# One block for attention and experts: seven units planned early, 60 chunks and 24 single tiles for 63 chunks and 9 halves

## Chip, cores and metric

The kernel runs on one core of a Trainium2 chip. The metric is the device time of one execution in microseconds. A core has TensorE (PE, with weight loads as PEld), VectorE (DVE), ScalarE (ACT), GpSimd (POOL) and SyncE (SP), which issues most DMAs here. Each engine takes its instructions strictly in the order in which the program writes them, and waits at semaphores.

## What is computed

One transformer layer with normalisation after each half, on 32 sequences of 512 tokens with 256 features; attention has 16 heads of 16, the second half 8 experts of which each token uses 2.

```python
def reference(x, w_qkv, w_proj, b_proj, Wg, W1, W2):
    q, k, v = heads(x @ w_qkv)                       # 16 heads of 16
    attn = softmax(q @ k.T * 16 ** -0.5)
    x = layernorm(x + (attn @ v) @ w_proj + b_proj)
    top_v, top_i = top_k(x @ Wg.T, 2)                # all 16384 tokens
    gates = softmax(top_v)
    # each expert takes its first cap = 5120 tokens, in order
    inp, gate = split(exp_batches @ W1)              # 256 -> 2 x 512
    exp_out = (gelu(inp) * gate) @ W2                # 512 -> 256
    out = segment_sum(gates * exp_out)               # back to the tokens
    return layernorm(x + out)
```

## The kernel before

It has three blocks, and each ends before the next begins: `attention`, `experts` and `final_norm`. x1 (the tokens after the first norm) and a table of rows sorted by expert lie in HBM.

**Attention** runs 35 iterations over the sequences, b = -1 to 33, as a pipeline: iteration b does the scores of sequence b, the values partly of b - 1, projection and norm of b - 1, the routing of b - 2, and loads and splits b + 1. The order on each engine is that of the hand-written lists in `ORDER`; a step is left out where its sequence doesn't exist. Iterations 32 and 33 thus hold only the rest of the last two sequences. PSUM has 7 banks that turn round and one for the values. Routing: `x1T`, `logit`, `logitT` and `place` are small PE rounds, DVE picks the two experts, POOL counts and finds slots, and eight scatters write the rows (256 features and gate numbers, 260 words) to the table (L610).

**The plan.** When all sequences are routed, PE sums the counts (L825), and DVE works out which table rows and which expert each unit of the expert block takes (L1203 to L1273), as numbers that SP reads into registers. There are 72 units: 63 chunks of 512 rows, then 9 half chunks of 256. That is always enough, whatever the routing; units over are computed on blank rows.

**Experts.** For unit n, SP loads 512 (256) rows in four quarters and their gate numbers (L1349, L1351), W1 of the unit's expert (1 MB, L229) and W2 (0.5 MB, L232); rows are three units ahead, W1 has two buffers, W2 one. DVE turns the rows (L1488). ACT casts tokens, W1, W2 and hidden values to float32r (high part), DVE subtracts for the low part (L1494, L1499, L1503, L1513), and each product is three float32r matmuls. PE does `hidden(n, f)` for four quarters f of the hidden features, 12 matmuls each with the tokens moving (L1393), and `output(n)`, 12 matmuls for each tile of 128 tokens with the 256 output features moving (L1407). Its order is hidden(n, 0), hidden(n, 1), output(n - 1), hidden(n, 2), hidden(n, 3); the two PSUM buffers of `hidden` alternate, so a quarter needs the product of the quarter two before:

```python
wait(pe, s_mul, n * FT + (f - 1))
```

ACT does gelu (L1440), DVE the product with the gate half (L1508), ACT scales the output by the gate (L1454), and POOL adds each tile's 128 rows to x1 by an indirect DMA (L1379). DVE's `meta(n)` (L1522 to L1526) prepares gates and row numbers in the middle of unit n, ahead of the products of quarters 2 and 3, and waits until the additions up to unit n - 2 have landed.

**Final norm** reads x1, normalises and writes the output.

Of the kernel before, what the change touches and what calls it, by code (L numbers as in the profile page):

```python
# [140 lines left out]
class Iteration:  # L141
# [36 lines left out]

    def bank(self, turn):
        return (self.b * len(TURNS) + PLACE[turn]) % BANKS  # L180
# [24 lines left out]
ROWS_LOADED = 16 * (QUARTERS + 1)  # L205
W1_LOADED, W2_LOADED = 16 * QUARTERS, 16


class Weights:
# [3 lines left out]
    def __init__(self, stacks, w2_buf, probs, w1, w2, s_raw1, s_raw2):  # L213
# [7 lines left out]
        self.raw1 = raw[:, 0:KT * 2 * FF].rearrange("p (k f) -> p k f", k=KT)  # L221
# [5 lines left out]
    def load_w1(self, engine, e, raw1, par):  # L227
        for a in range(QUARTERS):
            engine.dma_start(raw1[a * BLOCK:(a + 1) * BLOCK], self.w1_rows[e, a]).then_inc(self.s_raw1[par], 16)  # L229
# [5 lines left out]
class Plan:  # L235
# [7 lines left out]

    def __init__(self, sb, n_tokens, cap):
        self.per = cap // SEQ
        self.blank = EXPERTS * self.per
        halves = n_tokens * TOPK // (SEQ // 2) + EXPERTS - 1
        self.whole = (halves - EXPERTS) // 2
        self.n_halves = halves - 2 * self.whole
        self.n_units = self.whole + self.n_halves  # L250
        self.n_chunks = self.whole + (self.n_halves + 1) // 2
        self.numbers = sb("plan_numbers", [P, 2, self.n_units], U32)
        self.expert = sb("plan_expert", [P, self.n_units])

    def rows(self, engine, n):
        last = self.blank if n < self.whole else 2 * self.blank + 1
        return engine.value_load(self.numbers[0:1, 0, n:n + 1], min_val=0, max_val=last)

    def weights(self, engine, n):
        return engine.value_load(self.numbers[0:1, 1, n:n + 1], min_val=0, max_val=EXPERTS - 1)  # L260

    def tiles(self, n):

        return TILES if n < self.whole else TILES // 2
# [5 lines left out]
def attention(nc, x, w_qkv, w_proj, b_proj, w_gate, x1_dram, table, stacks, probs, weights, plan):  # L270


    n_seq = x.shape[0]
    cap = (table.shape[0] - SEQ) // EXPERTS
    per = cap // SEQ
    assert cap % SEQ == 0 and per % 2 == 0 and per <= n_seq - 2
# [5 lines left out]
    with ExitStack() as ctx:  # L282
# [11 lines left out]
        ps = [psum(f"ps{i}", [P, SEQ]) for i in range(BANKS)]  # L294
        ps_pv = psum("ps_pv", [P, SEQ])
# [17 lines left out]
        xs = [sb(f"xs{i}", [P, TILES, DIM]) for i in range(2)]  # L313
# [10 lines left out]
        q_stack, k_stack = stacks[:GROUPS], stacks[GROUPS:]  # L324
# [1377 lines left out]
```

## Time and profile before

| | |
|---|---|
| median of 3 runs | 3201.26 us (3200.75 to 3209.16) |
| the profiled execution | 3209.7 us, its span 3208.0 us |
| PE / DVE / ACT / POOL busy | 92% / 76% / 69% / 55% of the span |
| mean granted TensorE clock | 0.964 of full speed |
| DMA | 435 MB, mean 136 GB/s |

A stage is limited by the engine that is never idle in it; busy shares over the span mix the stages. Matmuls overlap, so their rate is read from start to start and not from durations. In the table of stages the clock is a share of full speed: 1.00 is 2.4 GHz, 0.50 is 1.2 GHz. In the timeline a row can merge several instructions (x2, x4).

### The profile page before, as it was taken

Reading aid. Unit: us, or ns where it says so; the run is one execution under the profiler, and the core shown is the slowest. Engines: PE = TensorE matmul, PEld = TensorE weight load, DVE = VectorE, ACT = ScalarE, POOL = GpSimd, SP = SyncE. Lnnn points to the kernel's source line nnn. Section 1 sums busy time; section 2 is a strip of 40 time slices with the busy share of each in tenths; the row PEclk is TensorE's granted clock in tenths of the full one; section 3 lists DMA queues with packets and bytes.
Section 4 is the critical chain, followed back from the end, with each engine's and each line's share of the span. In section 5 each row is a group of like instructions: output and inputs, shape, how many; then the busy total and the mean of one; then the engine's idle time right before and its main releaser. Section 6 shows DMA issues by size and latency. Waiting matters only on the chain. (4 is left out here: it accounts for less than half of the span.)

```text
span 3208.0 us, 63606 instructions
## 1 busy us (share of the span) xinstructions
PE 2957.3 (92%) x21035; PEld 1917.9 (60%) x21035; DVE 2438.4 (76%) x5268; ACT 2209.6 (69%) x4280; POOL 1768.7 (55%) x2036
## 2 busy tenths in 40 slices
PE   7999999999999999999999948999999999999950
PEld 4454544544444444544444426888888888888850
DVE  6888888888887888887888736766676667666769
ACT  3888888888887888887888735665566556655630
POOL 4567677776776767777677442343334433343334
PEclk8999999999999999999999968999999999999985
DMA  3555555433333333333333228777778777787859
GB/s 116 157 164 174 172 167 173 130 103 87 104 91 88 104 86 106 89 97 95 85 106 90 75 72 156 154 159 163 152 154 159 162 153 153 157 163 150 171 150 339
DMA packets 412529, 435.23 MB, mean 136 GB/s; under 512 B 223016, under 2 KB 313520, under 8 KB 412208
## 3 DMA queue, kind: packets, MB, share of 16 engines
q1 hardware_dynamic: 356144, 346.36, 43.1%
q0 software_dynamic: 51168, 67.68, 9.9%
q10 hardware_dynamic: 4896, 17.17, 1.4%
q8 instruction: 169, 2.77, 0.4%
q14 instruction: 152, 1.25, 0.1%
HBM read 183.93 MB, written 146.15 MB: 103 GB/s over the span
## 5 line engine op out<-in xcount | busy, mean ns | idle before, releaser
L1084 DVE TENSOR_REDUCE peak<-ps 128x1 f32<-128x512 f32 x2048 | 1320.7, 681 | 284.2 <-PE ps L782 278.2
L894 ACT ACTIVATE probs<-ps 128x512 f32<-128x512 f32 x2048 | 1109.6, 620 | 186.9 <-PE ps L792 178.9
L1379 POOL DMA_INDIRECT x<-out,token x270 | 435.1, 1612 | 746.8 <-ACT out L1454 602.2
L792 PE MATMUL ps<-stack 50*128 50x512 f32 x2048 | 730.3, 442 | 5.2 <-DVE peak L1084 2.7
L782 PE MATMUL ps<-stack 48*128 48x512 f32 x2048 | 723.3, 438 | 6.4 <-DVE peak L1084 2.9
L1393 PE MATMUL ps_hid<-x_hi,stack 128*128 128x512 f32 (+1 forms) x2304 | 688.7, 382 | 42.7 <-DVE x_lo L1494 30.0
L782 PEld LDWEIGHTS ps<-stack 48*128 48x128 f32 x2048 | 336.0, 188 | 424.2 <-issue 254.4
L810 PE MATMUL ps_pv<-probs,v 128*17 128x512 f32 x4096 | 544.1, 603 | 1.1 <-ACT probs L894 1.1
L1393 PEld LDWEIGHTS ps_hid<-x_hi,stack 128*128 128x128 f32 x2304 | 420.0, 189 | 131.5 <-issue 44.4
L1393 PE MATMUL ps_hid<-x_lo,stack 128*128 128x512 f32 (+1 forms) x1152 | 439.8, 382 | 0.0
L1508 DVE TENSOR_TENSOR hid<-ps_hid,act_in 128x512 f32<-128x512 f32 (+1 forms) x288 | 188.0, 656 | 320.7 <-ACT act_in L1440 320.6
L1407 PE MATMUL ps_out<-w_buf,h_hi 128*128 128x256 f32 x2160 | 386.7, 281 | 1.9 <-DVE h_lo L1513 1.9
L792 PEld LDWEIGHTS ps<-stack 50*128 50x128 f32 x2048 | 332.8, 187 | 39.5 <-ACT qk L833 14.5
L1440 ACT ACTIVATE act_in<-ps_hid 128x512 f32<-128x512 f32 (+1 forms) x288 | 163.8, 571 | 262.9 <-PE ps_hid L1393 262.9
L1407 PEld LDWEIGHTS ps_out<-w_buf,h_hi 128*128 128x128 f32 x2160 | 335.3, 188 | 7.8 <-issue 2.1
L610 POOL DMA_INDIRECT expert_rows<-row,slot x256 | 254.2, 993 | 105.8 <-issue 67.3
L1407 PE MATMUL ps_out<-w_buf,h_lo 128*128 128x256 f32 x1080 | 303.3, 281 | 0.0
L1393 PEld LDWEIGHTS ps_hid<-x_lo,stack 128*128 128x128 f32 x1152 | 217.2, 189 | 46.5
L546 POOL TENSOR_TENSOR qk<-qk 128x512 f32<-128x512 f32 x124 | 159.4, 1286 | 149.0 <-ACT qk L833 149.0
L833 ACT COPY qk<-ps 128x512 f32<-128x512 f32 x256 | 137.5, 589 | 121.7 <-PE ps L719 114.4
L1407 PEld LDWEIGHTS ps_out<-w_buf,h_lo 128*128 128x128 f32 x1080 | 203.4, 188 | 0.0
L1513 DVE TENSOR_TENSOR h_lo<-hid,h_hi 128x512 fp32r<-128x512 f32 (+1 forms) x288 | 187.2, 652 | 7.5 <-ACT h_hi L1446 0.4
(185 smaller groups left out, 4364.8 us busy)
## 6 DMA issues: line engine op xcount, KB each, us to landing
stack<-qk_hi SPq DMA_DIRECT2D x1020, 64.0 KB, 2.2
expert_rows<-blank SPq DMA_DIRECT2D x81, 520.0 KB, 4.1
probs<-in_L_ffn_W SPq DMA_DIRECT2D x144, 256.0 KB, 4.4
probs<-in_L_ffn_W SPq DMA_DIRECT2D x72, 512.0 KB, 5.9
raw_odd<-in_L_ffn_W SPq DMA_DIRECT2D x144, 256.0 KB
stack<-qk_lo SPq DMA_DIRECT2D x510, 64.0 KB, 2.2
quarters<-expert_rows SPq DMA_DIRECT2D x252, 128.0 KB, 6.1
xs<-in_L_attn_x SPq DMA_DIRECT2D x32, 512.0 KB, 4.2
```

The costliest lines, as they stand in the source:

```text
L610: pool.indirect_dma_start(table, bass.IndirectOffsetOnAxis(ap=slot[:, c:c + 1], axis=0), row[it.odd][:, t, :], None, bounds_check=EXPERTS ...
L782: pe.matmul(ps[it.bank(("rows", n))][:], q_stack[s][part, h, t * P:(t + 1) * P], k_stack[s][part, h, :], start=True, stop=True).then_inc(s ...
L792: pe.matmul(ps[it.bank(("cols", n))][:], k_stack[g][part, h, t * P:(t + 1) * P], q_stack[g][part, h, :], start=True, stop=True).then_inc(s ...
L810: last = pe.matmul(ps_pv[32 * h:32 * h + HD + 1, :], v[par][:, t, HG * g + h, :], probs[:, (HG * t + h) % RING, :], start=t == 0, stop=t = ...
L894: act.activation(probs[:, j % RING, :], ps[it.bank(("cols", s * UNITS + j))][:], ACT.Exp, scale=SCALE).then_inc(s_exp, 1)
L1084: dve.tensor_reduce(peak[s % 2][:, u:u + 1], ps[it.bank(("rows", n))][:], AX.X, ALU.max, negate=True).then_inc(s_max, 1)
L1379: pool.indirect_dma_start(x1_dram, bass.IndirectOffsetOnAxis(ap=token[n % 2][:, t:t + 1], axis=0), out[n % 2][:, t, :], None, bounds_check ...
L1393: last = pe.matmul(ps_hid[f % 2][:, part, 0:cols(n)], w[n % 2][k][:, w_cols], xx[n % 2][:, k, 0:cols(n)], start=i == 0, stop=i == 3 * KT - 1)
L1407: last = pe.matmul(ps_out[:, t, :], hh[n % 2][:, f, t * P:(t + 1) * P], w[n % 2][:, f, :], start=i == 0, stop=i == 3 * FT - 1)
L1440: act.activation(act_in[f % 2][:, 0:cols(n)], ps_hid[f % 2][:, 0, 0:cols(n)], ACT.Gelu).then_inc(s_gelu, 1)
L1508: dve.tensor_tensor(hid[f % 2][:, 0:cols(n)], ps_hid[f % 2][:, 1, 0:cols(n)], act_in[f % 2][:, 0:cols(n)], ALU.mult).then_inc(s_mul, 1)
L1513: dve.tensor_tensor(h_lo[n % 2][:, f, 0:cols(n)], hid[f % 2][:, 0:cols(n)], h_hi[n % 2][:, f, 0:cols(n)].bitcast(F32), ALU.subtract).then_ ...
```

## The change

- Attention and experts are one block. The expert buffers are laid over those of the attention (rows in `qk` and `blank`, tokens in `x_t`, `x_t_hi`, `w_qk_hi`, hidden values in `v` and `qk_hi`, outputs in `o` and `y`, the first W1 buffer in `xs`), and PSUM is one tensor. The query and key stacks are renumbered, so that the half that is free first holds the first W1.
- In iteration 31 PE also sums the counts of the thirty sequences routed so far (`early_total`), and DVE plans the first seven units from chunks that are already full (`plan_early`).
- SP loads rows and weights of the first units ahead of its last iteration. DVE and ACT split unit 0 in and behind iteration 32, and iteration 33 has an order of its own on PE, ACT and DVE, in which the routing of the last sequence stands between parts of units 0 and 1. POOL adds unit 0 to x1 ahead of the last scatter.
- The rest of the plan is cut in five parts, which DVE does in units 2, 3 and 4. SP waits for it, and for the last scatter, ahead of the loads for unit 7.
- 84 units: 60 chunks and 24 single tiles of 128 rows, 264 tiles in place of 270. From unit 7 on the singles are spread evenly, one to about 2.2 chunks; the last unit is a single.

```diff
+    def last(self):
+
+        return self.known and self.b == self.n_seq + 1
+
     def bank(self, turn):
+        if self.last():
+            return TAIL_BANKS[turn[1]]
         return (self.b * len(TURNS) + PLACE[turn]) % BANKS
...
+RING_X = 3
+EARLY = 7
+TAIL_BANKS = {("x1T", 0): 4, ("x1T", 1): 5, ("logit", 0): 6, ("logitT", 0): 7, ("place", 0): 6}
...
-        halves = n_tokens * TOPK // (SEQ // 2) + EXPERTS - 1
-        self.whole = (halves - EXPERTS) // 2
-        self.n_halves = halves - 2 * self.whole
-        self.n_units = self.whole + self.n_halves
-        self.n_chunks = self.whole + (self.n_halves + 1) // 2
+        tiles = n_tokens * TOPK // P + EXPERTS - 1
+        self.whole = (tiles - 3 * EXPERTS + TILES - 1) // TILES
+        self.n_single = -(-max(tiles - TILES * self.whole, 3 * EXPERTS) // TILES) * TILES
+        self.n_units = self.whole + self.n_single
+        self.n_chunks = self.whole - EARLY + self.n_single // TILES
...
+    def singles_before(self, n):
+
+        return max(n - EARLY, 0) * self.n_single // (self.n_units - EARLY)
+
+    def is_single(self, n):
+        return self.singles_before(n + 1) > self.singles_before(n)
+
+    def column(self, n):
+
+        n_single = self.singles_before(n)
+        c = self.whole + n_single if self.is_single(n) else n - n_single
+        return slice(c, c + 1)
...
-        return TILES if n < self.whole else TILES // 2
+        return 1 if self.is_single(n) else TILES
...
+        ps_hid = [ps_all[:, 2 * i:2 * i + 2] for i in range(2)]
+        ps_out = ps_all[:, 4:6].rearrange("p a (t c) -> p (a t) c", c=DIM)
+        quarters = [flat(tensor, [SEQ // BLOCK, WIDTH]) for tensor in (qk[0], qk[1], blank)]
+        meta_rows = [sb(f"meta_rows{i}", [P, TILES, ROW - DIM]) for i in range(RING_X)]
+        turned = x_t
+        x_hi = [x_t_hi[:], tokens_wide(w_qk_hi)]
+        x_lo = [x_t_lo[:], tokens_wide(w_qk_lo)]
...
+            def first_units():
+
+                sp.wait_ge(s_early, 2)
+                sp.wait_ge(s_scatter, SCATTERED * (n_seq - 2))
+                sp.wait_ge(s_xb, n_seq)
+                sp.wait_ge(s_lo, 4 * n_seq)
+                sp.wait_ge(s_fill, FILLED)
+                load_rows(0)
+                weights.load_w1(sp, plan.weights(sp, 0), 0)
+                sp.wait_ge(s_pv, n_seq * UNITS)
+                weights.load_w1(sp, plan.weights(sp, 1), 1)
+                load_rows(1)
+                weights.load_w2(sp, plan.weights(sp, 0))
+                load_rows(2)
 
             def body(it):
                 b = it.b
+                if it.last():
+                    first_units()
...
+                    if n + 3 == EARLY:
+                        sp.wait_ge(s_planned, 5)
+                        sp.wait_ge(s_scatter, SCATTERED * n_seq)
+                    expert = plan.weights(sp, n + 3)
+                    sp.wait_ge(s_w1, (n + 2) * KT)
+                    weights.load_w1(sp, expert, (n + 3) % 2)
...
+                    if it.last():
+                        pool.wait_ge(s_y, 16 * n_seq)
+                        add_unit(0)
...
+                    if it.known and b == n_seq - 1:
+                        pe.matmul(ps_m[:, EXPERTS:2 * EXPERTS], ones[:], row_count[:], start=True, stop=False)
+                        last = pe.matmul(ps_m[:, EXPERTS:2 * EXPERTS], ones[:], carry[:], start=False, stop=True)
...
+            def last_sequence(it):
+
+                for by, name in enumerate(("oT", "proj1")):
+                    wait_emptied(pe, s_free, it.emptied(name, -1))
+                ready(0)
+                hidden(0, 0)
+                hidden(0, 1)
+                round_(it, "x1T")
+                hidden(0, 2)
+                round_(it, "logit")
+                hidden(0, 3)
+                round_(it, "logitT")
+                ready(1)
+                hidden(1, 0)
+                hidden(1, 1)
+                round_(it, "place")
+                output(0)
+                hidden(1, 2)
+                total()
+                hidden(1, 3)
...
+                if it.last():
+                    high_w1(0, 0)
+                    high_w1(0, 1)
+                    high_x(0)
+                    high_x(1)
+                    gelu(0, 0)
+                    gelu(0, 1)
+                    empty("x1T")
+                    high_h(0, 0)
+                    high_h(0, 1)
+                    gelu(0, 2)
+                    empty("logit")
+                    high_w1(1, 0)
+                    gelu(0, 3)
+                    high_w1(1, 1)
+                    high_w2(0)
+                    high_h(0, 2)
+                    high_h(0, 3)
+                    leads()
+                    return
...
+            def plan_early():
+
+                full_total, e = plan.early_total[:], plan.expert[:, 0:EARLY]
...
+                dve.tensor_copy(plan.numbers[:, 1, 0:EARLY], e).then_inc(s_early, 1)
+                soon(dve.tensor_reduce(early_start, early_by, AX.X, ALU.max))
+                soon(dve.scalar_tensor_tensor(early_place, e, float(per), chunk_no[:, 0:EARLY], ALU.mult, ALU.add))
+                then_soon()
+                dve.tensor_tensor(plan.numbers[:, 0, 0:EARLY], early_place, early_start, ALU.subtract).then_inc(s_early, 1)
+                soon(dve.tensor_tensor(shift, own_full, ends, ALU.subtract))
+                then_soon()
+                soon(dve.tensor_scalar(shift, shift, float(EARLY), 0.0, ALU.add, ALU.max))
+                then_soon()
+                dve.tensor_tensor(plan.early_chunks[:], shift, own_full, ALU.min).then_inc(s_early, 1)
...
+                if it.last():
+                    turn_rows(1)
+                    low_x(1)
+                    product(0, 0)
+                    product(0, 1)
+                    low_h(0, 0)
+                    low_h(0, 1)
+                    product(0, 2)
+                    low_w1(1, 0)
+                    product(0, 3)
+                    route_top()
+                    low_w1(1, 1)
+                    route_experts()
+                    low_w2(0)
+                    route_chosen()
+                    route_hot()
+                    route_lead()
+                    meta(0)
+                    low_h(0, 2)
+                    low_h(0, 3)
+                    turn_rows(2)
+                    low_x(2)
+                    product(1, 0)
+                    product(1, 1)
+                    for n in range(2):
+                        route_gates(n)
+                    low_h(1, 0)
+                    low_w1(2, 0)
+                    route_place()
+                    low_h(1, 1)
+                    low_w1(2, 1)
+                    route_pos()
+                    low_w2(1)
+                    route_over()
+                    meta(1)
+                    second_half(1)
+                    return
...
+                        if it.known and b == n_seq:
+                            if (where, which) == (2, 11):
+                                turn_rows(0)
+                            elif (where, which) in ((2, 14), (2, 15)):
+                                low_w1(0, which - 14)
+                            elif (where, which) == (3, 1):
+                                low_x(0)
...
+                if it.known and b == n_seq - 1:
+                    plan_early()
...
+            for n in range(2, n_units):
+                first_half(n)
+                if n == 2:
+                    plan_experts()
+                elif n == 3:
+                    plan_places()
+                elif n == 4:
+                    plan_singles()
+                second_half(n)
+                if n == 2:
+                    plan_chunks()
+                elif n == 4:
+                    plan_parts()
```

Instructions inside `hidden`, `output`, `gelu`, `meta` and the like are those of before, with the unit's width.

## Rows read from the trace of the kernel before

**Rows 1.** The page's slices: TensorE's busy tenths in 40 slices of the span.

```profile
PE   7999999999999999999999948999999999999950
```

**Rows 2.** Table of stages: from:to, length, each engine's busy time, PE clock, DMA share, GB/s.

```profile
1889.70:1937.20 47.50, 3.22 (x29) 1.73 (x30) 21.39 (x108) 4.85 (x8) 16.68 (x31) 0.52 0.46 117
1937.20:2999.70 1062.50, 1060.70 (x6000) 921.17 (x6001) 725.00 (x1131) 633.05 (x1065) 396.20 (x246) 1.00 0.78 157
...
3008.50:3071.00 62.50, 54.81 (x458) 53.74 (x456) 49.94 (x109) 42.79 (x92) 22.73 (x14) 1.00 0.93 197
```

**Rows 3.** Timeline of the seam, all engines: start, duration, instruction, idle before it.

```profile
1883.49 6.14 PE L747 MATMUL ps<-w_out,o_t 128*128 128x256 f32 x16 [1.25 <-ACT o_t L833]
...
1889.66 0.69 DVE L984 TENSOR_TENSOR y<-ps,xb 128x512 f32<-128x512 f32 x1 [0.50 <-PE ps L747]
...
1896.60 1.38 DVE L1153 TENSOR_SCALAR row<-y,mv,rstd 128x256 f32<-128x256 f32 x4 [5.06 <-POOL rstd L637]
...
1920.07 0.97 POOL L610 DMA_INDIRECT expert_rows<-row,slot  x1 [0.30 <-issue]
...
1928.99 1.93 SPq L1349 DMA_DIRECT2D quarters<-expert_rows  x4
...
1937.22 1.19 PE L1393 MATMUL ps_hid<-x_hi,stack 128*128 128x512 f32 x2 [29.96 <-DVE x_lo L1494]
...
1939.93 1.28 ACT L1440 ACT_TABLE_LOAD   x1
```

**Rows 4.** Timeline of TensorE over one chunk unit, from output to output.

```profile
2498.91 0.40 PE L1407 MATMUL ps_out<-w_buf,h_hi 128*128 128x256 f32 x2
...
2504.59 0.62 PE L1393 MATMUL ps_hid<-x_hi,stack 128*128 128x512 f32 x2
...
2515.79 0.40 PE L1407 MATMUL ps_out<-w_buf,h_hi 128*128 128x256 f32 x2
```

**Rows 5.** Timeline of TensorE in the first half units.

```profile
3008.52 0.40 PE L1393 MATMUL ps_hid<-x_hi,stack 128*128 128x256 f32 x2
...
3014.12 0.40 PE L1407 MATMUL ps_out<-w_buf,h_hi 128*128 128x256 f32 x2
...
3022.68 0.47 PE L1393 MATMUL ps_hid<-x_hi,stack 128*128 128x256 f32 x2 [2.75 <-DVE hid L1508]
```

**Rows 6.** VectorE and GpSimd: timeline at the first half units, groups by shape.

```profile
3016.82 2.48 POOL L1379 DMA_INDIRECT x<-out,token  x1 [0.30 <-issue]
...
3021.72 0.22 DVE L1522 SCALAR_TENSOR_TENSOR gate_part<-meta_rows,plan_expert 128x2 f32<-128x2 f32 x1 [0.86 <-DMA x<-out,token]
...
L1513 DVE TENSOR_TENSOR h_lo<-hid,h_hi 128x512 fp32r<-128x512 f32 x200 | 137.1, 685 | 4.5
...
L1513 DVE TENSOR_TENSOR h_lo<-hid,h_hi 128x256 fp32r<-128x256 f32 x24 | 9.7, 419 | 1.0 <-ACT h_hi L1446 0.2
...
L1499 DVE TENSOR_TENSOR stack<-probs,stack 128x1024 fp32r<-128x1024 f32 x50 | 61.1, 1223 | 4.1 <-ACT stack L1432 4.1
```

**Rows 7.** Timeline of TensorE in the attention: true float32 matmuls and transposes.

```profile
1774.80 1.99 PE L747 MATMUL ps<-w_out,o_t 128*128 128x256 f32 x8
...
1783.31 0.66 PE L737 MATMUL ps<-ident,pv 128*128 128x128 f32 x4
```

**Rows 8.** Timeline of VectorE: an idle stretch, the plan's first and last work.

```profile
1860.70 0.25 DVE L975 RECIPROCAL rsum<-pv_t 128x16 f32<-128x16 f32 x1 [10.48 <-ACT pv_t L833]
...
1907.92 0.10 DVE L1205 TENSOR_SCALAR w_in<-ps_pv 128x8 f32<-128x8 f32 x1
...
1919.27 0.16 DVE L1273 TENSOR_SCALAR plan_numbers<-plan_expert 128x9 uint32<-128x9 f32 x1
```

**Rows 9.** Timeline of the end of the experts and the norm's first load.

```profile
3097.61 0.28 PE L1407 MATMUL ps_out<-w_buf,h_lo 128*128 128x256 f32 x1
...
3106.25 0.84 SPq L1601 DMA_DIRECT2D fy<-x  x2
```

**Rows 10.** Waits from 2100 to 2900: us in total, times, longest.

```profile
DVE hid L1508 <- ACT act_in L1440: 236.0, 143, 2.5
```

More of the change, by code:

```diff
@@ L524, in _, with add_unit @@
             pool.wait_ge(s_weights, 48)
+            def add_unit(n):
+                pool.wait_ge(s_scaled, scaled_before(n + 1))
+                wait(pool, s_add, added_before(n))
+                for t in range(plan.tiles(n)):
+                    pool.indirect_dma_start(
+                        x1_dram, bass.IndirectOffsetOnAxis(ap=out_token[n % 2][:, t:t + 1], axis=0), out[n % 2][:, t, :], None,
+                        bounds_check=n_tokens - 1, oob_is_err=False, compute_op=ALU.add).then_inc(s_add, 16)
             def body(it):
@@ new lines, in output @@
+            def output(n):
+                wait(pe, s_scaled, scaled_before(n))
+                pe.wait_ge(s_w2, n + 1)
+                pe.wait_ge(s_hlo, n * FT + FT)
+                for t in range(plan.tiles(n)):
+                    i = 0
+                    for f in range(FT):
+                        for hh, w in ((h_hi, w2_hi), (h_hi, w2_lo), (h_lo, w2_hi)):
+                            last = pe.matmul(ps_out[:, t, :], hh[n % 2][:, f, t * P:(t + 1) * P], w[n % 2][:, f, :],
+                                             start=i == 0, stop=i == 3 * FT - 1)
+                            i += 1
+                last.then_inc(s_out, 1)
@@ L822, in _ @@
             iterations(pe, n_seq, body)
[L823 to L825 removed]
+            for n in range(2, n_units):
+                ready(n)
+                hidden(n, 0)
+                hidden(n, 1)
+                output(n - 1)
+                hidden(n, 2)
+                hidden(n, 3)
+            output(n_units - 1)
@@ new lines, in gelu, with high_h, scale @@
+            def gelu(n, f):
+                act.wait_ge(s_hid, n * FT + (f + 1))
+                act.activation(act_in[f % 2][:, 0:cols(n)], ps_hid[f % 2][:, 0, 0:cols(n)], ACT.Gelu).then_inc(s_gelu, 1)
+            def high_h(n, f):
+                if f == 0:
+                    wait(act, s_out, n - 1)
+                act.wait_ge(s_mul, n * FT + (f + 1))
+                act.copy(h_hi[n % 2][:, f, 0:cols(n)], hid[f % 2][:, 0:cols(n)]).then_inc(s_hhi, 1)
+            def scale(n):
+                act.wait_ge(s_out, n + 1)
+                act.wait_ge(s_meta, n + 1)
+                wait(act, s_add, added_before(n - 1))
+                for t in range(plan.tiles(n)):
+                    act.activation(out[n % 2][:, t, :], ps_out[:, t, :], ACT.Copy,
+                                   scale=gate[n % 2][:, t:t + 1]).then_inc(s_scaled, 1)
@@ new lines, in widen @@
+            def widen(x, m):
+                return x.rearrange("p (n a) -> p n a", a=1).to_broadcast([P, x.shape[-1], m])
+            C, S, W = plan.n_chunks, plan.n_single, plan.whole - EARLY
+            total = work([P, EXPERTS])
+            reached = work([P, EXPERTS, per])
+            own_chunks = work([P, EXPERTS])
+            own_full = work([P, EXPERTS])
+            rest = work([P, EXPERTS])
+            tile_steps = work([P, TILES - 1])
+            rest_tiles = work([P, EXPERTS, TILES - 1])
@@ L1232, in _ @@
-            dve.tensor_scalar(plan.numbers[:, 1, 0:W], chunk_e[:, 0:W], EXPERTS - 1.0, None, ALU.min).then_inc(s_planned, 1)
-            then()
-            planned(dve.tensor_reduce(start, ended, AX.X, ALU.max))
-            planned(dve.scalar_tensor_tensor(place, chunk_e, float(per), chunk_no[:], ALU.mult, ALU.add))
-            then()
-            planned(dve.tensor_tensor(place, place, start, ALU.subtract))
-            then()
-            planned(dve.tensor_scalar(place, place, float(plan.blank), None, ALU.min))
```

769 lines of the change are left out of this document (385 added, 384 removed).

## Prediction

> **What bounds the kernel now.** I read the page's slices first [rows 1], then the table of stages [rows 2], then the timeline at the places where the bound changes. The slices show TensorE at nine tenths nearly everywhere, with a hole at the seam between attention and experts and an idle end, where the last norm runs. The stages put numbers on it: the seam is 47.5 us in which PE works 3.2; then come 1062.5 us of whole chunks in which PE works 1060.7. So while chunks run nothing but PE counts: a chunk unit costs what its matmuls cost. The norm at the end, without PE, isn't touched by the change.
>
> The price of a chunk is read off its own timeline [rows 4]. From the first output matmul of one unit (2498.91) to that of the next (2515.79) are 16.88 us: 48 output matmuls of 256 columns in 5.68 (118 ns each) and 48 hidden ones of 512 columns in 11.20 (233 ns). In the half units 48 hidden matmuls of 256 columns take 5.60, or 117 ns each [rows 5]. So from 512 to 256 columns time goes with the columns. The half units, however, are not bound by PE: six take 62.5 us, 10.4 each, with DMA at 0.93 [rows 2], against 5.60 + 24 x 0.118 = 8.4 us of matmuls.
>
> **The seam.** Before, PE ends the projections at about 1889.6 (6.14 us from 1883.49) and starts the first hidden matmul at 1937.22 [rows 3]. In between run the last sequence's norm (x1 is written at 1896.60), its routing, its scatter, the plan (1907.92 to 1919.4 on DVE, 11.5 us [rows 8]), and only then the first rows are fetched (1928.99). After, the first seven units are planned during the sequence before, their rows and weights come in while PE still works, and the routing of the last sequence is woven into units 0 and 1. What then ends last:
> - Unit 0 starts after the second y is added (1889.66 + 0.69) plus some delay from the splitting put ahead of it on DVE: 1891.
> - The clock is at its lower level in the seam (0.52 [rows 2]), and two matmuls take 1.19 at the restart [rows 3] against 0.62 in a chunk [rows 4]. So the first hidden quarter takes 5.6 us for 2.8, the second 2.8: 1899.6. The x1 transposes, by estimate 1 us, need the rows of 1896.60 + 1.38, which come a little later now: 1900.7.
> - DVE was held by that norm, and only then turns unit 1 and splits it (four operations of 0.69 as in [rows 6], 2.7 us). ACT does gelu behind it, after an ACT_TABLE_LOAD of 1.28 [rows 3], and the product follows: PE waits some 3.3 us, to 1904.
> - Two quarters and two routing rounds: 1911.4. The weights of unit 1 are late by some 3 us because DVE's queue has the routing ahead of the second split (1.22 [rows 6]): 1914.4.
> - Half of unit 1, the output of unit 0, the other half: 5.6 + 5.7 + 5.6 us and two tiny rounds: 1931.6.
>
> Before, the same point (hidden work of unit 1 done) is 1937.22 plus two chunks' hidden work (22.4) plus an output (5.68), plus 4.8 us for the cold start and a first wait: 1970.1. The seam thus gives 38 us. Each of the waits is my estimate, and each can be 2 to 3 us longer; if the whole weave fails, the gain is nothing.
>
> What is moved past other queues: on SP the first loads now stand ahead of the last x1 store, which would go out at 1898; they wait for nothing later than the last PV matmul, so the store isn't late. On POOL the additions of unit 0 go ahead of the last scatter, which ended at 1921 [rows 3]; with unit 0's output done at 1926 (below 1931.6 by half a unit's hidden work) and some 25 us for its scaling, its additions and the scatter, the scatter now ends near 1951. Unit 7's loads wait for it in unit 4, which begins two chunks after 1931.6, near 1965: hidden by 14 us. On ACT the routing's Exp between two gelus costs two more table loads of 1.28, inside the waits above. The early plan on DVE lies in its idle 10.48 us [rows 8] and costs nothing; without that cover it would be some 4 us.
>
> **The plan, in pieces.** It goes to DVE inside units 2 to 4. DVE waits 236 us for gelu in 800 us of chunks [rows 10], 5 us a unit, and five pieces of 2 to 3.5 us (the 11.5 us of old, rearranged, with a bit more) mostly fit. Two don't: after unit 2's last quarter, 3.5 us push the next first half back until unit 3's third product is about 2 us late; and the sync queue waits in unit 4 for the plan and the last scatter, so the w2 load of unit 5 comes some 2 us late. I take 4 us, from 0 (all in the waits) to 11.5 (none).
>
> **Units: 60 chunks and 24 singles for 63 chunks and 9 halves.** In rows of tokens that's less (264 tiles for 270), but each unit brings its whole weights. From the point above to the last output matmul, before takes 3097.7 - 1970.1 = 1127.6 us [rows 9]. After: the rest of unit 1 (5.7), 58 chunks (58 x 16.88 = 979.0), and 24 times s, what a single adds. The question is s.
> - PE: no row shows this matmul with 128 columns. From below, half of 117, 58 ns. From above, four passes as for true float32: the projections need 1.99 us for eight instructions of 256 columns, two instructions to a matmul [rows 7], so some 0.46 us a matmul for 0.117, and 0.23 at 128 columns. The nearest row by shape, 128-column transposes under 128 weight columns, is four in 0.66, some 120 ns apart [rows 7]. I take 117 ns, no gain under 256 columns: 48 x 0.117 + 12 x 0.118 = 7.0 us.
> - The Trainium skill speaks against quartered tiles here: "TensorE: Matmul & The Clock Gate", section LDWEIGHTS, has a weight load cost its columns at 1.2 per ns, whatever the moving width. That would be 107 ns for each of the 48, and s lower by 0.5, 11 us in the sum; the rows show only that a load is hidden within 117.
> - Waits: a unit's first quarter needs the third product of the unit before, this stands behind that unit's gate numbers on DVE, and these wait for the row additions of the unit before that one. The first halves show the price: chunk 62's output ended at 3008.52, its last addition was issued at 3016.82, the gate numbers came at 3021.72 after a wait for that DMA, and PE resumed at 3022.68 after 2.75 idle [rows 5, 6]: 14.2 us after the output, 14.4 with a 512-wide product. With a single n after a chunk, from its start: two quarters 2.8, output of the chunk to 8.5, two quarters 11.3, then the next chunk's hidden work and the single's output, 12.6: 23.9. The additions allow 8.5 + 14.4 = 22.9. So it just fits; at 58 ns PE would be done at 22.5 and wait to 22.9.
> - DVE in a single: three weight splits of 1.22 and the rest 128 wide at about 0.29 (419 ns at 256 and 685 at 512, extended [rows 6]), some 7 us, beside 2.7 for the next chunk: less than the 11.3. DMA: a chunk uses 0.78 x 16.88 = 13.2 us, a half 0.93 x 10.4 = 9.7 [rows 2], so 6.2 for the weights and 1.75 a tile; a single with its chunk 21.1 of 23.9 us. It fits, with little to spare.
>
> So s = 23.9 - 16.88 = 7.0, and 24 s = 169: after takes 5.7 + 979.0 + 169 = 1153.7, 26 us more than before. Bounds: 5.7 (58 ns, no wait), 6.0 with the wait, 9 (two more microseconds of waiting, as in the halves: 10.4 for 8.4), 12.6 (four passes: 48 x 0.233 + 1.4).
>
> **The end.** The last unit is a single behind a chunk. The chunk's four additions must land, 13.2 us after its output, before the single's can start; before, from the last output matmul to the norm's first load are 3106.25 - 3097.9 = 8.4 us [rows 9]. I add 4 (0 to 7).
>
> **The sum**: -38 + 4 + 26 + 4 = -4 us on the profiled execution's 3209.7, which is 8.4 above the median of 3201.26: 3197 us, no change that a measurement can tell (below 0.3%, 10 us).
>
> **Rivals.**
> 1. Four passes at 128 columns. For it: float32 in the other form shows that price, and every float32r row is 256 or 512 wide. Against: weights and tokens are of the same type as in the halves. s = 12.6, 13.3 with a late product in the next chunk: 24 s = 302 to 319, the units' term +159 to +176 in place of +26, the sum +129 to +146: 3330 to 3348. From s = 7.6 on the seam's gain is eaten up and the change is slower.
> 2. The singles stall on additions, w2 loads or DVE as the halves do, s = 8 to 9.5: 24 to 60 us more than forecast, 3221 to 3257. For it: the halves' 2 us; against: those follow each other, singles don't.
> 3. Faster: 128 columns in half the time of 256 and waits that mostly fit, s = 5.7 to 6.3: 17 to 31 less, 3166 to 3180. For it: time goes with columns from 512 to 256.
> 4. The seam isn't closed (unit 0 or the last routing held up in the order of ACT's or DVE's queue): 20 to 38 more, 3217 to 3235.
>
> **Chances.** Forecast 0.38, its own range 3184 to 3212; four passes 0.25; stalls 0.12; faster 0.18; seam 0.07. The forecast's band reaches a little over both bounds, so faster 0.24, same 0.28, slower 0.48. Range 3170 to 3345: it leaves out the fastest of case 3 and half of case 1.
>
> **What will show it.** In the new trace: PE's gap at the seam (47.5 before) should be three gaps of some 2 to 4 us, with the first hidden matmul near 1891. Start-to-start of 128-column matmuls: 58, 117 or 233 ns settles cases 1 and 3. The 48 output matmuls of one chunk to those of the next over a single should be 23.9 us apart; a DVE gate operation waiting for the additions, or a cast of w2 waiting for its DMA, would be case 2. The plan's pieces show as longer units 3 and 5. The prediction goes wrong if 128-column matmuls cost as 512, or if the weave loses what the gap gave.

## The result, and the profile after

The changed kernel takes 3267.18 us in the median of 8 runs (3262.56 to 3270.64), the kernel before 3202.55 (3200.75 to 3209.16): a ratio of 1.0199, 95% interval 1.0188 to 1.021. It is 2% slower. The forecast was 3197 us, no measurable change.

I read the new profile in the stages of the prediction. The stages of the changed kernel, with the columns of [rows 2]: the seam, from the end of the last projections to the end of unit 1's hidden work; the units, to the last output matmul; the end:

```profile
1900.80:1948.60 47.80, 34.98 (x175) 27.64 (x175) 27.24 (x69) 22.34 (x34) 15.20 (x19) 0.86 0.60 144
1948.60:3155.00 1206.40, 1169.42 (x7057) 1028.55 (x7055) 836.75 (x1526) 712.71 (x1324) 437.74 (x278) 0.99 0.79 161
3155.00:3267.60 112.60, 0.00 (x0) 0.00 (x0) 94.72 (x384) 0.47 (x1) 44.38 (x68) 0.52 0.86 301
```

| stage, from span to span (us) | before | after | difference | predicted |
|---|---|---|---|---|
| attention, to the end of the projections | 1889.6 | 1900.8 | +11.2 | 0 |
| seam, to the end of unit 1's hidden work | 80.5 | 47.8 | -32.7 | -38 |
| units, to the last output matmul | 1127.6 | 1206.4 | +78.8 | +26, and +4 for the plan |
| end and norm | 110.3 | 112.6 | +2.3 | +4 |
| sum | 3208.0 | 3267.6 | +59.6 | -4 |

So the seam did nearly what was forecast, and two stages lost what no term of the sum held: the attention, which I had taken as untouched, and the units. The waits say where. Waits of TensorE and GpSimd in the attention (100 to 1880 us; total, times, longest), of the kernel before and then of the changed one:

```profile
PE ps L693 <- POOL row L643: 18.2, 21, 5.1
...
POOL expert_rows L610 <- DMA expert_rows<-blank: 3.9, 4, 1.1
```

```profile
PE ps L845 <- POOL row L792: 39.3, 23, 18.2
...
POOL expert_rows L759 <- DMA expert_rows<-blank: 24.9, 7, 19.2
```

One wait of 18.2 us stands out. TensorE needs the normalised rows, GpSimd makes them behind its scatters, and the first scatter of that iteration waits for a fill of the table. Timeline of GpSimd at that place, and of TensorE at its restart:

```profile
652.17 1.13 POOL L759 DMA_INDIRECT expert_rows<-row,slot  x1 [19.21 <-DMA expert_rows<-blank]
...
668.88 1.11 PE L845 MATMUL ps<-ident,row 64*128 64x64 f32 x16 [18.19 <-POOL row L792]
```

Two places of the change lead to this, as experiment 1 will show. SyncE's fill of the blank chunk, the 81st, moved from behind the attention to the end of iteration 10, and the scatters of iterations 10 and later now wait for 81 fills where they waited for 80:

```diff
-                    pool.wait_ge(s_fill, (b - 1) * (16 * EXPERTS) if it.filling else 16 * EXPERTS * per)
+                    pool.wait_ge(s_fill, (b - 1) * (16 * EXPERTS) if it.filling else FILLED)
...
+                    if s == 3 and it.known and b == per:
+                        sp.dma_start(table_rows[EXPERTS * per], blank[:].rearrange("p t c -> p (t c)")).then_inc(s_fill, 16)
```

In iteration 10 the scatter thus waits for something that SyncE issues only at that iteration's end.

Waits of VectorE in the units of the changed kernel (1940 to 3155 us):

```profile
DVE gate_part L1503 <- DMA x<-o,out_token: 14.0, 3, 7.0
...
DVE gate_part L1503 <- DMA x<-y,out_token: 7.8, 3, 7.3
```

These are six waits, and three of them are long (7.0, 7.3 and 5.7 us): the gate numbers wait for the additions of the unit two before. Timeline of GpSimd, VectorE and TensorE at the first:

```profile
2221.64 1.55 POOL L668 DMA_INDIRECT x<-o,out_token  x1 [7.05 <-ACT o L1077]
2229.55 1.55 POOL L668 DMA_INDIRECT x<-o,out_token  x1 [6.35 <-issue]
2231.40 1.58 POOL L668 DMA_INDIRECT x<-o,out_token  x1 [0.30 <-issue]
2233.29 1.96 POOL L668 DMA_INDIRECT x<-o,out_token  x1 [0.30 <-issue]
...
2240.84 0.22 DVE L1503 SCALAR_TENSOR_TENSOR gate_part<-meta_rows,plan_expert 128x4 f32<-128x4 f32 x1 [7.01 <-DMA x<-o,out_token]
...
2242.07 1.19 PE L935 MATMUL ps<-w_qk_hi,stack 128*128 128x512 f32 x2 [7.45 <-DVE v L1485]
```

Normally 0.30 us lie between a chunk's additions. Here GpSimd issued one, then for 6.35 us nothing, with no wait that the trace names, then the other three. They land late, VectorE stands at its gate numbers with the products behind them, and TensorE restarts 7.45 us late at the lower level (1.19 us for two matmuls, 0.63 otherwise), so that this round takes 9.5 us more than its like. It happens three times with a cost of 9.5, 9.7 and 8.2 us, and once with 1.5: 29 us. The third is not quite the same: there GpSimd stands 6.1 us for the landing of a single's addition before it may begin the next unit's. The kernel before has such pauses too; its GpSimd timeline in the whole chunks has

```profile
2446.95 2.04 POOL L1379 DMA_INDIRECT x<-out,token  x1 [5.79 <-issue]
...
2921.63 1.55 POOL L1379 DMA_INDIRECT x<-out,token  x1 [5.96 <-issue]
```

and TensorE loses nothing by them. By the prediction's own count (an estimate) a row of chunks leaves the additions 8 us to spare, 22.5 us of TensorE's work against 14.4, more than these pauses.

The price of a regular single, in TensorE's timeline of the changed kernel (the first two rows are one chunk unit, from output to output, the next two a round of two chunks and a single; from then on each row begins a run of one kind of matmuls: a chunk's last two quarters, half a single, the same half behind a gap, the chunk's output, the single's other half, the next chunk's first two quarters, the single's output):

```profile
2057.36 0.40 PE L949 MATMUL ps<-w_buf,qk_hi 128*128 128x256 f32 x2
...
2074.18 0.40 PE L949 MATMUL ps<-w_buf,qk_hi 128*128 128x256 f32 x2
...
2157.40 0.40 PE L949 MATMUL ps<-w_buf,qk_hi 128*128 128x256 f32 x2
...
2199.01 0.40 PE L949 MATMUL ps<-w_buf,qk_hi 128*128 128x256 f32 x2
...
2204.66 0.63 PE L935 MATMUL ps<-x_t_hi,stack 128*128 128x512 f32 x2
...
2210.26 0.33 PE L935 MATMUL ps<-w_qk_hi,stack 128*128 128x128 f32 x2
...
2211.44 0.28 PE L935 MATMUL ps<-w_qk_lo,stack 128*128 128x128 f32 x1
2211.84 0.44 PE L935 MATMUL ps<-w_qk_hi,stack 128*128 128x128 f32 x2
...
2213.31 0.48 PE L949 MATMUL ps<-w_buf,qk_hi 128*128 128x256 f32 x2
...
2219.04 0.33 PE L935 MATMUL ps<-w_qk_hi,stack 128*128 128x128 f32 x2
...
2221.77 0.70 PE L935 MATMUL ps<-x_t_hi,stack 128*128 128x512 f32 x2
...
2227.45 0.40 PE L949 MATMUL ps<-w_buf,qk_hi 128*128 128x256 f32 x2
```

Half a single takes 2.73 us when nothing is in its way (2219.04 to 2221.77, 24 matmuls, 112 to 114 ns each) and 3.05 with a gap in its middle. The output takes 1.41, and the next chunk's two quarters are late by 0.63. In the regular rounds of two chunks and a single 41.6 us pass, two chunks are 33.64 of them (16.82 each here), so a single costs 7.96 us; 7.0 were forecast.

### The profile page after: what moved, and what is told of

It reads as the page before. It is cut to its first block and busy times, and to the rows that moved or that the text cites. A ratio compares the mean times of both kernels' runs of the same rounds, so it can differ in the third digit from the quotient of the medians.

```text
span 3267.6 us, 65576 instructions
## 1 busy us (share of the span) xinstructions
PE 3006.0 (92%) x21541; PEld 1966.6 (60%) x21541; DVE 2488.4 (76%) x5483; ACT 2245.2 (69%) x4432; POOL 1772.6 (54%) x2030
## 5 line engine op out<-in xcount | busy, mean ns | idle before, releaser
L1024 PE MATMUL ps<-probs,v 128*17 128x512 f32 x4096 | 543.2, 602 | 1.1 <-ACT probs L1168 1.1
L935 PE MATMUL ps<-x_t_hi,stack 128*128 128x512 f32 (+1 forms) x1344 | 381.7, 370 | 19.8 <-DVE v L1485 16.6
L935 PE MATMUL ps<-w_qk_hi,stack 128*128 128x512 f32 (+1 forms) x1344 | 364.0, 359 | 23.9 <-DVE v L1485 19.1
L949 PE MATMUL ps<-w_buf,qk_hi 128*128 128x256 f32 x2112 | 379.8, 281 | 1.4 <-DVE qk_lo L1490 1.4
L949 PEld LDWEIGHTS ps<-w_buf,qk_hi 128*128 128x128 f32 x2112 | 327.2, 188 | 7.3 <-issue 1.5
L949 PE MATMUL ps<-w_buf,qk_lo 128*128 128x256 f32 x1056 | 295.5, 280 | 0.0
L935 PEld LDWEIGHTS ps<-x_t_hi,stack 128*128 128x128 f32 x1344 | 238.9, 190 | 70.9 <-issue 21.0
L935 PEld LDWEIGHTS ps<-w_qk_hi,stack 128*128 128x128 f32 x1344 | 237.0, 192 | 69.2 <-issue 24.6
L935 PE MATMUL ps<-x_t_lo,stack 128*128 128x512 f32 (+1 forms) x672 | 247.7, 369 | 0.0
L935 PE MATMUL ps<-w_qk_lo,stack 128*128 128x512 f32 (+1 forms) x672 | 240.5, 358 | 0.0
```

The source lines that it names most:

```text
L935: last = pe.matmul(ps_hid[f % 2][:, part, 0:cols(n)], w[n % 2][k][:, w_cols], xx[n % 2][:, k, 0:cols(n)], start=i == 0, stop=i == 3 * KT - 1)
L949: last = pe.matmul(ps_out[:, t, :], hh[n % 2][:, f, t * P:(t + 1) * P], w[n % 2][:, f, :], start=i == 0, stop=i == 3 * FT - 1)
L1024: last = pe.matmul(ps_pv[32 * h:32 * h + HD + 1, :], v[par][:, t, HG * g + h, :], probs[:, (HG * t + h) % RING, :], start=t == 0, stop=t = ...
```

## The experiments

Runs of one group stand beside their own runs of the kernel before, so ratios are compared, and stages within profiles. Each run left one profile.

**1. The scatters without the 81st fill.**

```diff
-                    pool.wait_ge(s_fill, (b - 1) * (16 * EXPERTS) if it.filling else FILLED)
+                    pool.wait_ge(s_fill, (b - 1) * (16 * EXPERTS) if it.filling else 16 * EXPERTS * per)
```

> The changed kernel, but GpSimd's scatters from iteration 10 on wait for the 80 fills of the table only, as before the change, and not for the 81st, that of the blank chunk, which SyncE issues at the end of iteration 10. Theory A: in the changed kernel the scatter of iteration 10 stands 19.2 us on GpSimd for that fill, the normalised rows stand behind it, and TensorE idles 18.2 us; the time falls by 15 to 18 us from 3267 to about 3250 (1.015 of before), and the longest wait of TensorE for the normalised rows is back at about 5 us. Rival B: the idle time is taken up again further on in the attention, since its iterations have slack; the time falls by less than 5 us.

Measured: 3250.77 us, 1.0122 (1.0087 to 1.0156). The same wait in its profile, and what is left of GpSimd's for the fills:

```profile
PE ps L845 <- POOL row L792: 21.5, 24, 5.1
...
POOL expert_rows L759 <- DMA expert_rows<-blank: 5.7, 6, 1.1
```

The projections end 17 us earlier (1883.8 in place of 1900.8), and the ratio falls from 1.0199 to 1.0122. Theory A holds, and rival B's less than 5 us falls. The profiled execution itself doesn't show the gain as a whole: it was the longest of the four (3266.31 us), with a last norm of 122.8 us in place of 112.6 and units 4 us longer. The norm, which no edit touches, takes 108 to 123 us in the eleven profiles.

**2. Four buffers for gates and row numbers.**

```diff
-        gate = [sb(f"gate{i}", [P, TILES]) for i in range(2)]
+        gate = [sb(f"gate{i}", [P, TILES]) for i in range(4)]
...
-                wait(dve, s_scaled, scaled_before(n - 1))
-                wait(dve, s_add, added_before(n - 1))
+                wait(dve, s_scaled, scaled_before(n - 3))
+                wait(dve, s_add, added_before(n - 3))
```

The row numbers have four buffers in the same way.

> The changed kernel, but with four buffers in place of two for the gates and row numbers of a unit, so that VectorE's gate numbers wait for the additions of the unit four before, not two before. Theory A: GpSimd pauses 4.5 to 6.4 us ahead of an addition a few times; with singles the additions have about 1 us to spare, so VectorE waits about 7 us for them three times, and TensorE loses 8.9 to 10.3 us each time. The pauses stay, the waits of VectorE for additions go, and the time falls by 25 to 32 us to about 3238. Rival B: the additions are too slow in themselves; the wait moves to ScalarE, which may scale a unit only when the additions of the unit two before have landed, and the time falls by less than 8 us.

Measured: 3246.49 us, 1.0106 (1.0071 to 1.0141). GpSimd pauses at the same addition as before, but VectorE no longer waits for it:

```profile
2220.15 1.55 POOL L668 DMA_INDIRECT x<-o,out_token  x1 [7.05 <-ACT o L1077]
2228.26 1.55 POOL L668 DMA_INDIRECT x<-o,out_token  x1 [6.55 <-issue]
...
2232.31 0.21 DVE L1503 SCALAR_TENSOR_TENSOR gate_part<-meta_rows,plan_expert 128x4 f32<-128x4 f32 x1
```

From the start of unit 1's output to the last output matmul pass 1172.0 us, in the changed kernel 1200.8: 28.8 less, the 29 of the stalls. No wait of VectorE for additions is left, and none has moved to ScalarE. By the medians the gain is 21 us and by the ratios 30; theory A holds.

**3. The singles behind the chunks.**

```diff
-        return max(n - EARLY, 0) * self.n_single // (self.n_units - EARLY)
+        return max(n - self.whole, 0)
```

> The changed kernel, but with the 24 single tiles behind the 60 chunks, as the halves stood before, not spread. Theory A: a single takes its bytes: 6.2 us of weights and 1.75 us for its tile at a DMA share of 0.93 are 8.5 us, so 24 in a row take about 205 us, bound by DMA, and a chunk without a single keeps 16.82; against 7.98 for a spread single that is 13 us more, and the three stalls of 29 us of the spread singles go: 3245 to 3260. Rival B: in a row each waits for the product, the additions and the weights of the one before, 10 us or more each: 3285 or more. Rival C: the place doesn't matter, within 5 us of 3267.

Measured: 3307.06 us, 1.0308 (1.0274 to 1.0343): theory A falls, and rival B is what happens, though hardly by the additions. The stretch of the singles, with the columns of [rows 2]:

```profile
2934.80:3194.00 259.20, 221.59 (x1418) 219.16 (x1416) 152.83 (x416) 129.70 (x326) 46.19 (x27) 0.74 0.67 154
```

24 singles take 259 us, 10.8 each, and not because of their bytes: the DMA share is 0.67. The engines wait for one another, TensorE up to 4.1 us at a time for the product, ScalarE 17.8 us in all for W2, VectorE for additions only once, 1.5 us. TensorE is idle for 38 us of the stretch. Its matmuls take the other 222, where 24 singles of some 6.8 us at the upper level would be 163 (an estimate from 112 and 118 ns a matmul): its granted clock is 0.74 in the mean, at the lower level after such waits. Spreading the singles out was right: it is worth 35 to 40 us, even with the three stalls.

**4. Halves in place of singles.** The same planner with parts of 256 rows: 64 chunks and 8 halves, spread in the same way.

```diff
+PARTS = 2
+PART = SEQ // PARTS
...
-        tiles = n_tokens * TOPK // P + EXPERTS - 1
-        self.whole = (tiles - 3 * EXPERTS + TILES - 1) // TILES
+        tiles = n_tokens * TOPK // PART + EXPERTS - 1
+        self.whole = (tiles - (PARTS - 1) * EXPERTS + PARTS - 1) // PARTS
...
-        return 1 if self.is_single(n) else TILES
+        return TILES // PARTS if self.is_single(n) else TILES
```

> The changed kernel with 64 chunks and 8 half units of 256 rows in place of 60 chunks and 24 singles, planned and spread by the same code; seam, early plan and the fill's wait as in the changed kernel. Theory A: the singles are the loss, since a matmul of 128 columns costs nearly what one of 256 does (112 to 117 ns): from the end of unit 1's hidden work 62 chunks of 16.82, the rest of unit 1 in 5.7 and 8 halves of about 9.3 us (8.4 of matmuls and 0.9 around it) are 1123 us in place of 1206, so the time falls by 83 us to about 3184, and to 3194 with one stall by additions. Rival B: spreading part units into the chunks is itself the loss, as every part unit leaves the additions no slack: most of 8 halves stall by 8 to 10 us, and the time stays above 3230.

Measured: 3205.92 us, 0.9993 (0.9978 to 1.0008). TensorE's timeline, from a chunk's output over a half to the output two chunks on, and at the one long wait:

```profile
2156.26 0.40 PE L951 MATMUL ps<-w_buf,qk_hi 128*128 128x256 f32 x2
...
2199.25 0.40 PE L951 MATMUL ps<-w_buf,qk_hi 128*128 128x256 f32 x2
...
2458.07 1.19 PE L937 MATMUL ps<-w_qk_hi,stack 128*128 128x512 f32 x2 [9.48 <-DVE v L1487]
```

A half in a regular round costs 9.3 us (43.0 less two chunks of 16.87), as expected, so 8 halves and 4 chunks more are 142 us where 24 singles were 191. One half met a pause and cost 12.4 us more. Theory A holds in its mechanism, and rival B falls, but the gain is less than forecast (3194 with one stall): the units take 1142 us where it had 1123, and the stall is 12.4 of that. Twice the rows of a single cost 1.3 us more: the 12 output matmuls of the second tile take 1.4, and 48 hidden matmuls take nearly the same at 256 columns (117 ns each) as at 128 (112 to 114).

**5. The changed kernel once more**, in the second group.

> The changed kernel once more, so that the runs of this group have it beside them on the same chip. Expected 1.0199 of before, as measured first, give or take 0.3%; the three stalls behind GpSimd's pauses and the 18 us wait for the fill stand where they stood in the first profile if they belong to the program, and elsewhere if they are chance.

Measured: 3269.72 us, 1.0187 (1.0164 to 1.021). In the order of the additions, GpSimd pauses ahead of number 65, 118, 125, 185, 231 and 245 in both profiles, and in those of experiments 1 and 2. The pauses are no chance of one run, and the wait for the fill is there again, 18.2 us. Their price varies. The first two stalls cost 9.2 and 10.0 us here, the third, ahead of which the single's addition landed sooner, only 2.1:

```profile
3074.27 0.71 PE L935 MATMUL ps<-w_qk_hi,stack 128*128 128x512 f32 x2 [2.43 <-DVE v L1485]
```

With 3 us behind addition 125 and 1.6 more it is 26 us in all, for 29 in the first profile.

**6. Both edits together.**

> The changed kernel with both edits: scatters that don't wait for the 81st fill, and four buffers for gates and row numbers. Theory A: the two losses lie in different stages and add up: 16 and about 25 us less than the changed kernel in the same group, 1.007 to 1.009 of before; what is left above before is the price of the singles, 24 of 7.98 us. Rival B: one of them was partly chance or is taken up elsewhere: less than 30 us in all, 1.011 or more.

Measured: 3224.86 us, 1.004 (1.0026 to 1.0054); 45 us below the changed kernel beside it, a little better than expected. The two losses add up: no rival B. What remains is still slower than before, although its seam is 33 us shorter.

**7. Halves and both edits.**

> The changed kernel with 64 chunks and 8 spread halves for 60 chunks and 24 singles, and with both edits. Theory A: the seam's gain of about 33 us then shows nearly alone: from the halves alone (0.9993 of before) 16 us for the fill and 12 us for the one stall left go: 0.990 to 0.992 of before, about 3178 us. Rival B: the halves cost as much as they save once the stall is gone, and the time is not below 0.996.

Measured: 3177.5 us, 0.99 (0.9883 to 0.9918): faster than both kernels. With the columns of [rows 2], its seam, from the first hidden matmul to about two microseconds past unit 1's hidden work, and its units:

```profile
1881.00:1928.50 47.50, 36.47 (x182) 29.05 (x183) 26.67 (x65) 23.67 (x37) 15.31 (x18) 0.86 0.64 140
1928.50:3056.00 1127.50, 1121.65 (x6553) 982.58 (x6552) 787.38 (x1309) 677.41 (x1173) 443.77 (x284) 1.00 0.80 156
```

TensorE is busy in all but 6 us of the units, which take 1132 us from the end of unit 1's hidden work, 5 more than before. The seam gives the 33 us again (47.5 for 80.5). The medians differ by 35, but the sum is not that simple: between this profile and that of before the units give 5 us back and the norm 2, and the attention is 10.5 us shorter (1879.1 for 1889.6). No experiment explains that last term; without the wait for the fill the attention took 1879 to 1886 us in three profiles.

**8. 64 columns in a single's hidden matmuls.**

```diff
+                            m = cols(n) if cols(n) > P else P // 2
...
-                            last = pe.matmul(ps_hid[f % 2][:, part, 0:cols(n)], w[n % 2][k][:, w_cols],
-                                             xx[n % 2][:, k, 0:cols(n)], start=i == 0, stop=i == 3 * KT - 1)
+                            last = pe.matmul(ps_hid[f % 2][:, part, 0:m], w[n % 2][k][:, w_cols],
+                                             xx[n % 2][:, k, 0:m], start=i == 0, stop=i == 3 * KT - 1)
```

> The changed kernel, but the hidden matmuls of a single tile move only 64 of its 128 columns; the other 64 rows of a single are left out of the hidden product. Theory A: a float32r matmul of so few columns is not limited by them: 48 of them still take about 5.5 us, 112 ns from start to start, and the time stays within 10 us of the changed kernel. Rival B: time goes with the columns below 128 too: 56 ns each, 2.7 us less in a single, and TensorE then waits for the additions or VectorE instead; the 24 matmuls of half a single take 1.4 us in place of 2.74.

Measured: 3298.48 us, 1.0264 (1.0246 to 1.0282). TensorE's timeline in half a single:

```profile
2100.79 0.30 PE L936 MATMUL ps<-x_t_hi,stack 128*128 128x64 f32 x2
...
2101.04 0.39 PE L936 MATMUL ps<-x_t_hi,stack 128*128 128x64 f32 x2
2101.26 0.28 PE L936 MATMUL ps<-x_t_lo,stack 128*128 128x64 f32 x1
2101.38 0.39 PE L936 MATMUL ps<-x_t_hi,stack 128*128 128x64 f32 x2
```

Three matmuls in 0.34 us, 112 ns each, with half the columns: theory A's floor holds, and B falls. What theory A did not expect is that the kernel becomes slower by 29 us. Behind the 64-column matmuls 11 of the chunks' outputs and 5 of their pairs of hidden quarters take some 1.5 us longer, at a granted clock below 1.00 and with no gap of TensorE over 0.2 us in them or just before them: some 24 of the 29 us. Experiment 5's profile has no such stretch. Two outputs of this kernel, the first with the fall and the second without:

```profile
2093.61:2100.79 7.18, 7.18 (x49) 7.18 (x50) 6.21 (x11) 4.90 (x9) 1.28 (x1) 0.78 0.76 117
2136.57:2142.30 5.73, 5.73 (x49) 5.73 (x49) 4.75 (x10) 4.54 (x9) 1.28 (x1) 1.00 0.87 132
```

The same 48 matmuls take 7.18 us at a granted clock of 0.78 and 5.73 at 1.00, although TensorE was busy all the while. What in the 64-column matmuls brings the clock down stays open.

**9. A hundred more instructions on GpSimd.**

```diff
+            for i in range(100):
+                pool.memset(spare[:, i:i + 1], 0.0)
```

> The changed kernel with 100 tiny memsets added to GpSimd's program ahead of the first sequence, on a buffer that nothing reads. In the profiles of the changed kernel GpSimd pauses ahead of the additions number 65, 118, 125, 185, 231 and 245 of 264, in every run of it. Theory A: the pauses belong to places in GpSimd's program (60 additions lie between most of them), so that 100 more instructions move them: they come some 20 to 30 additions earlier (about 40, 100, 160 and 220 for those 60 apart), and TensorE's three long stalls are then at other units. Rival B: they belong to the additions or to the count of its DMAs: they stay at 65, 125, 185 and 245.

Measured: 3272.02 us beside 3211.75 for the kernel before, one run each. The pauses stay at 65, 118, 125, 185, 231 and 245. My theory A falls. Experiments 4 and 7, with other units, have them at 65, 118, 185, 231 and 245 too; the kernel before pauses inside units at 114 and 227, four earlier than 118 and 231, as it issues four additions fewer ahead of its last scatters. So they don't go with the number of instructions; the number of additions behind the last scatter fits every pause inside a unit. It fits the kernel before also at 61, 121, 181 and 241, which is four less than 65, 125, 185 and 245: these begin a unit there, and the gap ahead of each of the four is 10.27 or 10.28 us, where that ahead of a chunk's first addition is mostly 9.51.

```profile
2474.14 1.54 POOL L1379 DMA_INDIRECT x<-out,token  x1 [10.27 <-issue]
```

What GpSimd does in the pauses stays open.

## Why the prediction was wrong

- **The sum.** Two omissions and a price explain the miss: 17 us of the fill, 29 us of stalls, 22 us of dearer singles. With them the forecast's -4 becomes +64. The seam gave 5 less, and the last single, which waits for its own values and runs its output at the lower level, cost 3 more. Chunks that were 0.06 us quicker, the plan and the end give 7 back, and the attention without the fill was 6 us shorter than that of before, whose profiled execution was 7 us above its median. That is +59; measured were +59.6. That it comes out so closely is in part luck: the stalls were 26 us in the repeat, and the norm alone differs by more between profiles than the end's 2 us. The measured 3267 us lie within the stated range up to 3345 only because that range took in half of rival 1, whose mechanism did not occur.
- **The first step that failed**: "What is moved past other queues". It counted what SyncE and GpSimd issue at the seam, and left out a DMA that the same diff moved into iteration 10, 1250 us before the seam, and the constant that the scatters wait for. The prediction took everything ahead of the seam as unchanged; experiment 1 gives those 17 us back.
- **The second**: "The additions allow 8.5 + 14.4 = 22.9. So it just fits", against 23.9 us of TensorE's work. That was right for the regular rounds, which show no wait for additions, but it left one microsecond and took GpSimd's 0.30 us between additions as fixed, so the wait was put at nothing. Pauses of 5.79 and 5.96 us stood in the trace of before. Experiment 2 takes the wait away and with it 28.8 us of the units. Rival 2 named the right waiter (VectorE's gate numbers behind the additions), but as a steady 1 to 2.5 us a single, not as three stalls of 9.
- **The price of a single** was right in its main term and a little short: 112 to 114 ns for the forecast 117, 1.41 for 1.4 us of output; missing were a gap of 0.3 us in the single's first half and 0.63 in the chunk behind it. 7.96 for 7.0 us is 22 us over 24 singles. Two numbers beside it were off. By its own sum the change breaks even at s = 7.2, not at 7.6, once the plan and the end are counted. And the 23.9 us from one chunk's output to the next over a single hold only where chunks and singles alternate: here another chunk's first half lies between, and it is 27.3. Rival 1 (233 ns) and rival 3 (58 ns) both fall by one row.
- **What sets that floor.** Experiment 8 shows that it isn't the columns that move; no run shows what it is. The Trainium skill, "TensorE: Matmul & The Clock Gate", section LDWEIGHTS, puts a weight load at its columns by 1.2 per ns, some 107 ns for 128 of them, and what moves isn't in the formula; the rows agree to within 5 to 7 ns. By that rule, an estimate, the term would have been 11 us smaller, by the rows it is 4 to 6.
- **The seam** was right in its mechanism and gave 32.7 for 38. Unit 0 starts 1.8 us behind the projections, and three waits of TensorE follow:

```profile
1902.63 0.70 PE L935 MATMUL ps<-x_t_hi,stack 128*128 128x512 f32 x2 [1.81 <-DVE y L1562]
...
1913.13 1.12 PE L845 MATMUL ps<-ident,row 64*128 64x64 f32 x16 [4.66 <-DVE row L1781]
...
1917.63 1.22 PE L935 MATMUL ps<-x_t_hi,stack 128*128 128x512 f32 x2 [3.38 <-DVE v L1485]
...
1929.88 1.22 PE L935 MATMUL ps<-w_qk_hi,stack 128*128 128x512 f32 x2 [2.98 <-DVE stack L1476]
```

The last two are what I had put at 3.3 and 3 us. The first, for the normalised rows of the last sequence, I had put at next to nothing (1899.6 to 1900.7, transposes included). I had also put the lower level of the clock on unit 0's first quarter, which ran at the upper one; it came behind the second and third wait instead, where 12 matmuls took 5.4 us for 2.8 and 24 took 7.2 for 5.6. Rival 4 falls.
- **The plan's pieces** took 0.6 and 1.6 us in units 3 and 5, 2.2 for the 4 forecast.

So the change bundles a gain of 33 us with a unit mix that costs 50 (191 for 142) and two waits that cost 46; experiment 7 keeps the first almost alone.

## What to carry to other kernels

When a schedule leaves a wait one microsecond to spare, look for the longest irregular pause of the engine that it waits for, in the trace of before, and price the rounds that it will hit; a second pair of small buffers cost nothing here and took the wait off the path. Follow every semaphore whose count a diff changes to all who wait for it, also far from the place that the change is about. And before tiles are cut smaller to save padding, price a tile at the floor of its instructions: here 128 rows cost 7.96 us, 256 rows 9.3 and 512 rows 16.8 to 16.9.

## What the runs showed of the hardware

- A float32r matmul of 64 or 128 moving columns, each with a weight load of its own, follows the one before by 112 ns; one of 256 by 117 to 118, one of 512 by 233.
- In experiment 8 the mean granted clock was 0.78 of full speed in an output stretch behind 64-column matmuls, with no idle time of TensorE in that stretch; 16 stretches of that profile were slowed so.
- GpSimd pauses ahead of the same additions in every profile of the changed kernel and of its variants, whatever units surround them and whether or not 100 instructions stand before. Where such an addition stands inside a chunk's four, the gap is mostly 4 to 7 us in place of 0.30; ahead of a unit's first addition it holds the usual wait as well, and the pause can't be told apart.
